# Eight-core decoder: cross-attention scores in float32 on row quarters of TensorE, and a squared constant for FP4 rounding

## The diff under test

q stays in SBUF as the projection leaves it, and k likewise (kT). GpSimd makes four copies of each, multiplied by a 0/1 column (own_head) that keeps one head out of every four. A matmul on 32 rows (four heads of 8 features) then gives one head's score against each of the four copies: float32, 32 rows, 480 or 512 columns, and the four quarters of the rows write four banks. The HBM scratch tensors and the three-way splits go. The maximum goes by one small DMA into two rows of a bfloat16 tile that holds the penalty too (bias_pen, four rooms filled by VectorE). In FP4 the two VectorE steps on the exponent become one ScalarE square, written as bfloat16; both the adding and the taking are on VectorE. The weight tables use the same path. The order lists and bank numbers of all engines are new.

```diff
-TERMS = 6
-PR = 2 * HD * TERMS
+HPG = 4
+U = NH // HPG
+RG = HPG * HD
+ROOMS = 4
...
-                pe.matmul(out[:, 0:4 * LC].rearrange("p (h k) -> p h k", h=4), identb[:],
-                          pen[:].unsqueeze(1).broadcast_to([P, 4, LC]), start=True, stop=False)
-                for t in range(2):
-                    pair = 2 * i + t
-                    last = pe.matmul(out[:, 2 * t * LC:2 * (t + 1) * LC].rearrange("p (h k) -> p h k", h=2),
-                                     q6[0:PR, g, pair, b * L:(b + 1) * L], k6[0:PR, g, pair, :, b * P:b * P + LC],
-                                     start=False, stop=(t == 1))
+                for out in outs:
+                    pe.matmul(out[:, 0:HPG * LC].rearrange("p (h k) -> p h k", h=HPG), identb,
+                              pen[:].unsqueeze(1).broadcast_to([P, HPG, LC]), start=True, stop=False)
+                for i, out in enumerate(outs):
+                    at = slice(i * RG, (i + 1) * RG)
+                    pe.matmul(out[:, 0:HPG * LC].rearrange("p (h k) -> p h k", h=HPG), one[at, g, b * L:(b + 1) * L],
+                              k_own[at, :, j * P:j * P + LC], start=False, stop=True,
+                              tile_position=(i * RG, 0)).then_inc(ranked, 1)
...
-                for h in range(4 * i, 4 * i + 4):
-                    at = (h % 4) * P
-                    last = pe.matmul(out[:, at:at + P], k6[0:NR, g, h // 2, h % 2, b * P:(b + 1) * P],
-                                     q6[0:NR, g, h // 2, b * L:(b + 1) * L], start=False, stop=(h % 4 == 3))
+                for i, out in enumerate(outs):
+                    pe.matmul(out[:], select, bias_pen[:, j % ROOMS, HPG * i:HPG * (i + 1), :].rearrange("p h q -> p (h q)"),
+                              start=True, stop=False)
+                for i, out in enumerate(outs):
+                    at = slice(i * RG, (i + 1) * RG)
+                    pe.matmul(out[:].rearrange("p (h q) -> p h q", h=HPG), kT[at, j * P:(j + 1) * P],
+                              q_own[at, g % 2, :, b * L:(b + 1) * L], start=False, stop=True,
+                              tile_position=(i * RG, 0)).then_inc(scored, 1)
...
+            def pen_room(r):
+                dve.wait_ge(penT_ready, 1)
+                dve.tensor_copy(bias_pen[:, r], penT[:].unsqueeze(1).broadcast_to([P, NH, P])).then_inc(pen_spread, 1)
...
+            def key_own(i, h):
+                pool.wait_ge(kT_ready, i + 1)
+                pool.tensor_scalar(k_own[:, h, i * H2:(i + 1) * H2], kT[:, i * H2:(i + 1) * H2],
+                                   w["own_head"][:, h:h + 1], None, ALU.mult).then_inc(k_ready, 1)
+
+            def query_own(g, h):
...
+                pool.tensor_scalar(q_own[:, g % 2, h], one[:, g], w["own_head"][:, h:h + 1], None,
+                                   ALU.mult).then_inc(q_ready, 1)
...
-            def store_keys(i, n):
-            def place_keys(g):
-            def store_queries(g, n):
-            def place_queries(g):
-            def store_shifts(g):
+            def place_shifts(g, b):
...
+                for t in range(2):
+                    row = b * 2 * NH + t * NH
+                    sp.dma_start(bias_pen[LC + t:LC + t + 1, j % ROOMS], nT[row:row + NH, g]).then_inc(n_placed[j], 16)
...
-        dve.mark(dve.eng.tensor_scalar(m.bitcast(I32), a.bitcast(I32), 0x7F800000, None, ALU.bitwise_and),
-                 self.name, "binades", i)
-        dve.mark(dve.eng.tensor_scalar(m, m, 1.0, MAGIC, ALU.max, ALU.mult), self.name, "magics", i)
+    def squaring(self, act, i, a, m):
+        act.wait_ge(self.scaled, i + 1)
+        act.activation(m, a, ACT.Square, scale=SQUARED).then_inc(self.squared, 1)
...
-        dve.mark(dve.eng.scalar_tensor_tensor(a, a, BELOW, m, ALU.mult, ALU.add), self.name, "added", i)
-        pool.tensor_tensor(a, a, m, ALU.subtract).then_inc(self.rounded, 1)
+        dve.mark(dve.eng.scalar_tensor_tensor(a, m, STEP0, a, ALU.add, ALU.add), self.name, "added", i)
+        dve.mark(dve.eng.scalar_tensor_tensor(a, m, STEP0, a, ALU.add, ALU.subtract), self.name, "rounded", i)
```

More of the change, by code:

```diff
@@ L41 @@
 PHASES = 8
-LATE_TAKEN, LATE_UNSCALED = 4, 6
+LATE_UNSCALED = 6
 NEG = -float(2 ** 30)
 EPS = 1e-5
-MAGIC = 1.5 * 2 ** 22
-BELOW = 1.0 - 2.0 ** -24
+STEP0 = 85.0 * 2 ** 16
+SQUARED = math.sqrt(2.0 ** 22 / 6)
+SIXTH = (1.0 + 2.0 ** -23) / 6
 def run(engine, stages, banks=None):
@@ L61 @@
     "tensor": """
[L62 to L81, removed]
@@ new lines @@
+        turn0.2@2 inverse.0@4 inverse.1@6 mixes.0@0 mixes.1@5 keys.0@3 finals.0@7 finals.1@2 keys.1@4 any_rows@1
+        inverse.2@6 gates.2@0 mixes.2@5 pen_turn@3 rank_product@7 finals.2@2 turn1.0@4 queries.0@6 turn1.1@1
+        queries.1@0 peaks.00@5372 peaks.01@4610 turn0.3@5 spectra.3@3 peaks.10@7254 gates.3@6 turn_shifts.0@1
+        peaks.11@0631 turn1.2@7 inverse.3@2 queries.2@5 mixes.3@4 scores.00@7206 scores.01@5431 finals.3@7
+        peaks.20@2065 turn_shifts.1@4 values.0@7 values.1@3 weigh.00@1 peaks.21@4270 scores.10@3651 turn1.3@4
@@ new lines @@
+        weigh.01@2 queries.3@7 scores.11@0346 weigh.10@5 peaks.30@1720 weigh.11@3 turn_shifts.2@4 turn_raw.00@6
+        values.2@1 peaks.31@7425 turn_on.00@0 values.3@1 turn_raw.01@6 turn_raw.10@0 kv_rows.0@7 scores.20@4132
+        scores.21@5670 turn_on.01@4 weigh.20@1 turn_on.10@3 turn_raw.11@2 turn_shifts.3@5 kv_sums.0@6 weigh.21@7
+        turn_raw.20@0 turn_on.11@5 project.0@2 turn_on.20@4 scores.30@3617 scores.31@5024 turn2.0@3 project.1@6
+        weigh.30@1 turn_raw.21@7 weigh.31@5 turn_on.21@0 ffn_hidden.0@6241 turn2.1@3 turn_raw.30@7 turn_raw.31@5
@@ L235 @@
 EARLY = [(n, P) for n in ("wkT", "icos", "isin", "ssT", "finT", "wqT", "wvT")]
-EARLY += [(n, 1) for n in ("bk", "ss_b", "bq")]
+EARLY += [(n, 1) for n in ("bk", "ss_b", "bq")] + [("own_head", HPG), ("identb", P // 2), ("select", P // 2)]
 LATE = [(n, P) for n in ("woT", "aWT", "xWqT", "xWkT", "xWvT", "xWoT", "dist", "V2")]
@@ L299, in __init__, with of @@
         self.am, self.sc, self.rs = (sb(f"{name}_{n}", [P, count, nb]) for n in ("am", "sc", "rs"))
-        self.scaled, self.rounded, self.ready = (sem(f"{name}_{n}") for n in ("scaled", "rounded", "ready"))
+        self.scaled, self.squared, self.ready = (sem(f"{name}_{n}") for n in ("scaled", "squared", "ready"))
         self.ready_late = sem(name + "_ready_late")
+    def of(self, t, i, like):
+        return t[0:like.shape[0], i, 0:like.shape[1]]
     def peaks(self, dve, i, x):
-        dve.mark(dve.eng.tensor_reduce(self.am[:, i], x, AX.X, ALU.max, apply_absolute_value=True),
+        dve.mark(dve.eng.tensor_reduce(self.of(self.am, i, x), x, AX.X, ALU.max, apply_absolute_value=True),
@@ L374, in decoder @@
     ident = w["ident"]
-    identb = sb("identb", [P, P], BF16)
+    identb, select = (w[n].bitcast(BF16) for n in ("identb", "select"))
     half = sb("neg_half", [P, GB])
@@ L433, in decoder @@
     qx, qh = Quant("qx", sem, sb, G, GB * NB), Quant("qh", sem, sb, B, NBH)
-    w_am, w_sc, w_rs = (sb("w_" + n, [P, 4 * NB]) for n in ("am", "sc", "rs"))
-    w_a, w_m = sb("w_a", [P, 4 * P]), sb("w_m", [P, 4 * P])
+    qw = Quant("qw", sem, sb, 3, 4 * NB)
+    w_a, w_m = sb("w_a", [P, 3, 4 * P]), sb("w_m", [P, 3, 4 * P], BF16)
     n0, n1, n2, n3, n4, n4b, n5 = (Norm(n, sem, norm_room) for n in ("n0", "n1", "n2", "n3", "n4", "n4b", "n5"))
@@ L444, in decoder @@
                         "ctx_loaded out_stored")
-    k_stored, k_placed, q_stored, q_placed, n_stored, n_placed, parts_placed = sems(
-        "k_stored k_placed q_stored q_placed n_stored n_placed parts_placed")
+    n_placed = [sem(f"n_placed{j}") for j in range(B)]
+    parts_placed = sem("parts_placed")
     half_set, weights_made, decayed, cosine, states_ready, taps_made, taps_ready, spec_made, spec_ready = sems(
@@ L455, in decoder @@
         "masks_ready any_made any_ready pen_turned penT_ready")
-    k_made, kT_ready, k_high, k_left, k_mid, k_low, ones_ready = sems(
-        "k_made kT_ready k_high k_left k_mid k_low ones_ready")
-    k_zeroed = [sem(f"k_zeroed{g}") for g in range(G)]
-    xT1_ready, qT_ready, q_high, q_left, q_mid, q_low = sems("xT1_ready qT_ready q_high q_left q_mid q_low")
+    k_made, kT_ready, k_ready, pen_spread = sems("k_made kT_ready k_ready pen_spread")
+    xT1_ready, qT_ready, q_ready = sems("xT1_ready qT_ready q_ready")
     ranked, maxed, shifts_ready, n_turned, nT_ready = sems("ranked maxed shifts_ready n_turned nT_ready")
@@ L483, in decoder @@
               (gu_low[:].rearrange("p c k -> p (c k)"), KC[2], 2 * D), (w["wd"], P, IN)]
+    t_rows = lambda i: tables[i][0]
+    t_a, t_m = ((lambda i, room=room: room[0:tables[i][1], i, 0:tables[i][2]]) for room in (w_a, w_m))
     moves = []
@@ L611, in queries, with peaks @@
                 by_feature("q", g, (qT_ready, g + 1), xT1_ready, w["wqT"], xT[:, g])
-            def peaks(g, b, i):
-                u = U * (GB * g + b) + i
-                out = banks.take(pe, "peak", u, (maxed, u + 1))
```

(177 more changed lines are left out.)

345 lines of the change are left out of this document (133 added, 212 removed).

## The computation

```python
# layer 0, cross-attention: 16 heads of 8 features
Q = split_heads(q @ w_q.T + b_q); K = split_heads(k @ w_k.T + b_k)
scores = einsum('bhqd,bhkd->bhqk', Q, K) / sqrt(8)
scores = where(mask == 0, -1e9, scores)
weights = softmax(scores)
# layer 1, FP4 (E2M1) of both weights and activations, blocks of 16
scale = max(max(abs(xb)) / 6, 1e-12);  xn = xb / scale
q = GRID[searchsorted(MID, abs(xn))] * sign(xn) * scale   # GRID 0 .5 1 1.5 2 3 4 6
# FFN: fp4(silu(gate) * up) @ fp4(w_down).T, with fp4(x), fp4(w_gate), fp4(w_up)
```

## Where the time went without the edit

| what | value |
|---|---|
| median of 3 runs | 190.67 us (190.58 to 191.72) |
| profiled execution, its span on the slowest core | 189.9 us |
| PE busy, instructions | 146.7 us (77%), 1080 |
| DVE busy, instructions | 141.3 us (74%), 450 |
| ACT busy | 107.1 us (56%) |
| POOL busy | 77.6 us (41%) |
| chain that ended last | PE 41%, DVE 35%, DMA 8%, ACT 4%, POOL 4%, issue 4% |
| HBM read, written | 6.95 MB, 3.74 MB |
| PEclk, slices 13 and 14 of 40 (57 to 66.5 us) | 6, 6 tenths |

### One profiled run, no edit

How to read it: one execution, slowest core, us unless ns; L and a number is a source line. 1 busy time by engine, 2 the same in 40 slices (tenths; PEclk the granted TensorE clock), 3 DMA queues, 4 the chain that set the end, 5 groups by cost and what they waited for, 6 DMA issues and landing times.

```text
span 189.9 us, 3373 instructions; the slowest of 8 cores (183.9 to 189.9 us)
## 1 busy us (share of the span) xinstructions
PE 146.7 (77%) x1080; PEld 107.3 (56%) x1080; DVE 141.3 (74%) x450; ACT 107.1 (56%) x280; POOL 77.6 (41%) x119
## 2 busy tenths in 40 slices
PE   0046899985976999999999999978764468765483
PEld 0035687673653567677776878757553235344372
DVE  3548879675796796985436607749999998999991
ACT  5465287687520057776795779999870263322211
POOL 8658518679020000001213402241633757788610
PEclk9999999999696699999999999999978586999969
DMA  5998004569779100000000000000000000000003
GB/s 71 205 224 290 0 0 156 116 165 299 190 181 240 23 7 12 5 7 3 0 3 0 2 0 3 0 0 2 0 3 0 0 0 0 2 0 0 0 3 112
DMA packets 14498, 11.04 MB, mean 58 GB/s; under 512 B 1616, under 2 KB 13680, under 8 KB 14480
## 3 DMA queue, kind: packets, MB, share of 16 engines
q1 hardware_dynamic: 14480, 10.82, 22.1%
HBM read 6.95 MB, written 3.74 MB: 56 GB/s over the span
## 4 chain that ended last, share of the span: by engine, by line
PE 41%; DVE 35%; DMA 8%; ACT 4%; POOL 4%; issue 4%; SPq 3%; DVEq 0%
DMA x<-in_x 5%; PE bank L662 4%; PE bank L643 4%; PE bank L707 4%; PE bank L647 4%; PE bank L622 4%; DVE nm L1002 4%; DVE wide L1077 3%; PE bank L626 3%; DVE n_st L255 3%; DMA q<-s_q 3%; POOL n_rs L271 2%; DVE q L323 2%; DVE k L333 2%; DVE q L329 2%
## 5 line engine op out<-in xcount | busy, mean ns | idle before, releaser
L271 POOL TENSOR_TENSOR n_rs<-n_ve,neg_half 128x2 f32<-128x2 f32 x28 | 20.1, 725 | 64.0 <-DVE n_ve L266 61.3
L1002 DVE TENSOR_REDUCE nm<-bank 128x4 f32<-128x480 f32 x32 | 19.9, 653 | 7.5 <-PE bank L626 6.5
L281 ACT ACTIVATE xn<-x,n_nb,n_rs 128x128 f32<-128x128 f32 x40 | 17.5, 489 | 12.4 <-DVE n_nb L275 12.4
L1325 ACT ACTIVATE probs<-bank 120x512 f32<-120x512 f32 x32 | 17.6, 600 | 8.4 <-PE bank L647 8.4
L622 PE MATMUL bank<-pen,identb 128*128 128x480 bf16 x32 | 14.3, 448 | 4.4 <-DVE nm L1002 2.8
L824 PE MATMUL bank<-guT,xT 128*128 128x352 f32 x32 | 13.3, 571 | 3.7 <-ACT xT L1237 3.7
L255 DVE BATCH_NORM_STATS2 n_st<-x 128x6 f32<-128x128 f32 x48 | 11.5, 281 | 5.1 <-DMA x<-in_x 4.8
L626 PE MATMUL bank<-k,q 96*128 96x240 bf16 x64 | 14.4, 314 | 0.0
L1237 ACT COPY xT<-bank 128x256 f32<-128x256 f32 x24 | 8.8, 376 | 7.7 <-PE bank L503 7.7
L958 DVE TENSOR_TENSOR x<-bank,x 128x256 f32<-128x256 f32 x12 | 5.1, 422 | 10.0 <-PE bank L512 6.3
L647 PE MATMUL bank<-q,k 100*128 100x128 bf16 x128 | 12.4, 218 | 0.0
(11 more groups left out here) (226 smaller groups left out, 434.9 us busy)
## 6 DMA issues: line engine op xcount, KB each, us to landing
k<-s_k SPq DMA_DIRECT2D x8, 192.0 KB
q<-s_q SPq DMA_DIRECT2D x4, 384.0 KB, 5.0
s_k<-k SPq DMA_DIRECT2D x2, 384.0 KB, 3.5
s_q<-q SPq DMA_DIRECT2D x4, 192.0 KB, 4.1
all_late<-in_all_late SPq DMA_DIRECT2D x1, 755.0 KB, 11.4
all_rows<-in_all_rows SPq DMA_DIRECT2D x1, 576.0 KB, 9.6
x<-in_x SPq DMA_DIRECT2D x4, 128.0 KB, 5.6
ctx<-in_ctxT SPq DMA_DIRECT2D x1, 512.0 KB, 10.8
```

What stands on the lines that cost most here:

```text
L271: pool.tensor_tensor(self.rs[:, g, :], self.ve[:, g, :], self.half[:], ALU.pow).then_inc(self.rstd_ready, 1)
L281: last = act.activation(out[:, b, :], x[:, b, :], ACT.Identity, bias=self.nb[:, g, b:b + 1], scale=self.rs[:, g, b:b + 1])
L1002: dve.tensor_reduce(nm[:, g, b, :, 2 * i:2 * i + 2].rearrange("p j s -> p s j"), banks.of["peak", u][:, 0:4 * LC].rearrange("p (s j k) -> ...
L1325: act.activation(probs[:, j % 2, 4 * i:4 * i + 4, :].rearrange("p h q -> p (h q)"), banks.of["score", u][0:LC, :], ACT.Exp, scale=float(HD ...
```

## On the chip

Slower: a run takes 2.4% more time than it did.

| | before | after |
|---|---|---|
| median, 4 runs each, same chip | 190.62 us (189.94 to 191.72) | 195.06 us (194.61 to 195.88) |
| ratio after to before | | 1.0241, 95% interval 1.0189 to 1.0292 |
| span of the profiled execution | 189.9 us | 192.8 us |
| PE busy, instructions | 146.7 us, 1080 | 151.4 us, 1016 |
| DVE busy | 141.3 us | 124.8 us |

The account below looks back on a forecast made before the run. It took HBM copies of q and k to bound the start, TensorE and VectorE together to about 120 us, VectorE from 150 us. Savings of 6, 4 and 6 us sum to 16: 190.7 to about 174.5 us, range 166 to 184.

Parts of the forecast that it names:

- The round trip through HBM saves about 6 us: Before the attention: dropping q and k copies in HBM saves 5.15 us DMA and some splitting, less first GpSimd copies.
- TensorE's own work hardly changes if the quarters run side by side: Attention scores and peaks: four float32 row quarters at once plus four penalties take 1.74 us for four banks against 1.80.
- The strongest way to the other side: Attention: row quarters run one after another, 38 us more, about 212 us; chance 0.08 for slower overall.
- The half-clock stretch should shrink and scores start between peaks: 4 us: Near 57 to 66 us, TensorE granted 0.6 of its clock: q and k at hand would gain an estimated 4 us.
- In the tail 6 us come off VectorE and so off the end: Tail from 150 us: dropping exponent steps saves 10.2 us of VectorE, takings moved from GpSimd return 3 to 4.
- three savings: The forecast's gains: about 6 us from the HBM round trip, 4 in the half-clock stretch, 6 in the tail.

## Review

### Why the prediction was wrong

The change made the kernel 4.4 us slower (195.06 us against 190.62, ratio 1.0241). The main causes are two, both in the attention: the copies of k and q fill GpSimd's list for 26 us, and 2.7 us came back when the eight copies of k alone were moved to ScalarE; and the float32 row quarters give TensorE about 4 us more work where it has no time to spare. With the copies of k moved and the quarters read in bfloat16, which takes 11.6 us of their work away, the kernel took 182.1 us, 0.9518 of the kernel before. What the new rounding saves in the tail doesn't cover the two.

**"The round trip through HBM saves about 6 us."** This step failed. The 5.15 us DMA wait did vanish, and the first maximum of the scores, on VectorE, starts 7.5 us earlier. But the FFN that follows the attention starts 7.4 us later. The forecast took the copies of k and q for a small deduction and never priced them. They are 28.4 us of GpSimd: 13.9 for eight of 512 columns, 14.5 for sixteen of 256. The chain of waits runs through GpSimd without a break from 24.2 to 50.0 us, and the rsqrt and bias steps of the layer norms stand in the same list behind the copies. From 48.5 to 51.7 us TensorE stood still for the result of such a rsqrt, which had waited behind two copies of q. GpSimd's mean load of 46% says nothing of this: between 30 and 46 us it was busy for 16.00 of 16 us. With the eight copies of k alone moved to ScalarE the ratio was 1.0097, 2.7 us less. With those of q moved too, the first of them ahead of the second half of k, it was 1.0218: the wait had only moved to ScalarE's list. What the copies of q cost where they stand was not measured.

**"TensorE's own work hardly changes if the quarters run side by side."** The mechanism was right, the size was not. They do run side by side: four take 1.08 us for 512 columns, where one float32 matmul of 512 columns on all rows takes 0.86, a speed-up of 3.2. The sum assumed a whole four and 0.22 us for each penalty. The Trainium skill, "TensorE: Matmul & The Clock Gate", section "Measured speedup vs the span model", gives 3.07 for four row tiles of 512 columns; the trace is near it. Per four banks the trace after has 0.95 + 1.08, 2.03 us for scores against 1.80 before. For peaks it has 0.91 + 1.02, 1.93 us (chain of after), against four times 0.41, 1.66 (timeline of before, start to start):

```profile
67.06 0.37 PE L622 MATMUL bank<-pen,identb 128*128 128x480 bf16 x1
67.27 0.37 PE L626 MATMUL bank<-k,q 96*128 96x240 bf16 x2
67.47 0.37 PE L622 MATMUL bank<-pen,identb 128*128 128x480 bf16 x1
```

Eight times 0.23 + 0.27 is 4.0 us more. From 70 us to the FFN TensorE was busy for 32.41 of 32.70 us, so such work reaches the end. That was shown in bulk: with q and k read as bfloat16 the quarters lost 11.6 us of work and the kernel 9 to 11. That these particular 4 us cost 4 us was not isolated; it is the same kind of work in the same place, and with the copies of k moved TensorE idled no longer up to the FFN than in the kernel before (18.7 us against 19.4), so that what was left there was busy time. The strongest way to the other side, quarters one after another at 212 us, did not happen; the kernel got slower in another way.

**"The half-clock stretch should shrink and scores start between peaks: 4 us."** Half right, and no gain. Scores do start among the peaks (the first exponential at 57.9 us against 69.8). But the stretch at reduced clock grew. On the slowest core the granted clock up to the FFN fell from 0.95 to 0.93, on the median core from 0.99 to 0.92. On the slowest core after, TensorE was granted 1.2 GHz in three stretches, from about 32 to 39, 52 to 56 and 66 to 70 us, and it had idled just before each, at 28.7 to 30.2, at 48.5 to 51.7 and at 64.5 to 66.1 us; the second of these was the wait for GpSimd. An estimate from the two clocks puts the added loss on the slowest core at up to 0.07 x 102.7 less 0.05 x 95.3, 2.4 us. No run held the clock fixed, so its share is not shown.

**"In the tail 6 us come off VectorE and so off the end."** The work went, 7.9 us of it (34.46 us to 26.59); the tail, from the first FP4 gate matmul on, went from 39.4 us to 38.5 on the slowest core and to 37.2 on the median one. The step that failed is that VectorE's busy time is the tail's length. After, VectorE idles for 11.9 of 38.5 us. TensorE's clock explains little of it: before, the tail took 38.8 to 39.7 us on all cores, at granted clocks from 0.76 to 0.88; after, 37.0 to 37.8 us on the seven cores at 0.79 to 0.84 and 38.5 on the one at 0.77, so at most about 1.4 us goes with the clock. The price of the rounding depends on the order around it: with the old rounding put back in the new order the ratio was 1.0579, 6.4 us more, while with the square put in the old order it was 0.9916, 1.6 us less. So in the new order the square is worth its 6 us, but that order starts from a tail 5 us longer. The obvious explanation, that the new order of the tail is at fault, is not shown and was contradicted in part: with the old relative order put back around the square on VectorE, ScalarE and GpSimd, and TensorE's list left as new, the ratio was 1.0452, 4.0 us worse. It may be that each order fits its own arithmetic; that was not tested. What would be the best order for the square is open.

**The sum.** At the start of the FFN the slowest core of after is 7.4 us late: TensorE is busy for 5.2 us more and idle for 2.2 us more. The copies of k on GpSimd account for 2 to 3 us, since without them the FFN starts 2.2 us earlier and the idle time is 3 us less. The 5.2 us hold the 4.0 of the quarters and penalties and at most 2.4 of clock; they were not separated further. Later stretches give 4.5 us back (3.6 before the first gate matmul, 0.9 in the tail), which leaves 2.9 us in the profiled spans and 4.4 in the medians. On the median core the FFN is 11.6 us late, so more is lost there than these terms explain, and the rest is open. The range of 166 to 184 us rested on three savings that were added up. Two had no price for what replaced them, the copies of k and q and the new interleaving; the third did price the takings that moved to VectorE, but took VectorE's work for time.

### What to carry to other kernels

When a transfer is replaced by copies on an engine, price the copies by rows of that engine and operation, and write down what stands behind them in that engine's list: here a 5 us DMA wait became a 26 us queue. When a small-tile form replaces a full one, take the overlap as measured (3.2 of 4) and multiply the difference by its count, since a quarter of a microsecond sixteen times is 4 us on an engine with no idle time. Work taken from a busy engine shortens a stage only if the next wait is shorter; read the idle time of the other engines before counting it. And compare a granted clock over all cores before making it a cause: on the two slowest cores it was 0.88 before and 0.77 after in the tail, and over all cores 0.76 to 0.88 and 0.77 to 0.84.

### What the runs showed of the hardware

- GpSimd's multiplication by a per-partition column takes 1.56 us for 512 float32 columns (up to 2.51) and 0.92 us for 256. Its operation on two tensors of 512 columns takes 1.16 us before and 1.06 after. The operation with one tensor operand was the slower of the two. ScalarE makes the same 512-column copy in 0.61 us (chain) to 0.72 (timeline). The Trainium skill, "GPSIMD Engine Reference", section "4.1 Engine selection", has the one-input form as the quicker one; the measurement here decides against that for this form.
- Four float32 row quarters overlap at 3.2, and in bfloat16 four of 480 columns take 0.32 us where one such matmul takes 0.20 to 0.21, an overlap of 2.5: the shorter matmuls gained less here.
- In the tail the granted clock differs between cores of one execution that do the same work: 0.76 to 0.88 before, with 34.4 to 34.6 us of VectorE's work on each core. TensorE took 28.1 us for its 110 matmuls there at 0.76 and 25.7 at 0.88, and the tail was 39.4 us long either way.
- Up to the FFN of layer 0 four cores of before were granted 1.00 of the clock, while all eight of after fell to 1.2 GHz for a while (0.92 to 0.95 on average). On the slowest core of after each such stretch followed idle time of TensorE.
